# Attention key-tile loop: row sums one key tile later, normalisation moved from the last stage into the attention stage

## The chip, the cores and the metric

The kernel runs on one core of a Trainium2 chip. The metric is the device time of one launch in microseconds (us). The times of the kernel before are the median of three runs.

## The reference

The input x has shape (4, 56, 56, 256): 4 images of T = 3136 tokens with 256 channels. Two layers with residuals are computed:

```python
def _L0_conv_ref(x, w_qkv, w_proj):          # 8 heads of 32 channels
    qkv = jnp.einsum('bhwc,cd->bhwd', x, w_qkv)
    qkv = qkv.reshape(b, h * w, 3, nh, hd).transpose(2, 0, 3, 1, 4)
    q, k, v = (qkv[0], qkv[1], qkv[2])
    attn = jnp.einsum('bnqd,bnkd->bnqk', q * scale, k * scale)
    attn = jax.nn.softmax(attn, axis=-1)
    out = jnp.einsum('bnqk,bnkd->bnqd', attn, v)
    return jnp.einsum('bhwc,cd->bhwd', out, w_proj)

def _L1_conv_ref(x, Wf, bf, Wg, bg, Wh, bh): # attention along each image row
    f, g, h = x @ Wf + bf, x @ Wg + bg, x @ Wh + bh
    attn = jax.nn.sigmoid(jnp.einsum('bhik,bhjk->bhij', f, g))
    return jnp.einsum('bhij,bhjo->bhio', attn, h)

x = x + _L0_conv_ref(_gn(x), L0_conv_w_qkv, L0_conv_w_proj)   # _gn: GroupNorm, 32 groups
x = x + _L1_conv_ref(_gn(x), L1_conv_Wf, ...)
```

## The kernel before

The kernel has three parts, one after the other, with a barrier between them. Each is written by hand as five instruction streams, one for each engine, that meet at semaphores. Nothing is reordered: each engine works through its list, and an instruction whose semaphore has not come holds up everything behind it on that engine.

`part_a` transposes x, normalises it and makes q, k and v in DRAM scratch. The change does not touch it.

`part_b` is the attention over all token pairs. Its work is cut into 56 units: 4 images, 2 groups of 4 heads, 7 blocks of 448 queries (`CW`). A unit runs over `NK` = 25 key tiles of 128 keys. For a key tile n:

- TensorE makes the scores of 4 heads (`score_tile`, L738, 12 matmuls) into PSUM banks of one of two sides, n % 2, and one bank that both sides share.
- ScalarE takes the exponential in two instructions (L884), into a ring `prob` of 8 tiles.
- TensorE multiplies by the values, `LAG` = 2 key tiles later (`weighted_values`, L748), into `out_ps`.
- VectorE adds the probabilities up, elementwise over 4 x 448 columns, into two accumulators `part` (`add_probs`, L781 for the first two sums, L785 for the others): 22 instructions in a unit. The last tile (kt 24) is not added.

A unit is ended inside the next one. `row_sums` (L763, L766) sums the accumulators and the last tile over the partitions with 12 matmuls by ones, into the bank of a side that is just free. It waits for VectorE's last addition. `copy_out` (L791) and `copy_sums` (L796) take both results out on ScalarE, and SyncE stores the undivided attention (L713) and the sums (L716). The place of this among the key tiles is set by `LAG`: `row_sums` stands behind the scores of tile 2, and the scores of tile 3 wait for `sum_copied`.

`part_c` first turns the sums into inverses: they are loaded spread over 128 partitions (`flat`), inverted on VectorE (L1391), stored (L1113) and loaded again, broadcast over the 32 rows of each head (L1074). Then, for each block of 448 tokens (7 in an image): the attention is loaded (L1070), divided on GpSimd (L1309), split in a high and a low part for the matmuls (ScalarE L1244, VectorE L1324), projected on TensorE (L234 to L236, 12 matmuls), and added to x on VectorE (L1337). The second layer follows. The blocks of image b + 1 are projected while the second layer works on image b; those of image 0 come first, alone. A block's slot is one of `AR` = 3.

On data within bounds the branch `fast()` of `part_b` is taken; `exact()` is another branch, for large scores, and does not run here.

Of the kernel before, what the change touches and what calls it, by code (L numbers as in the profile page):

```python
# [38 lines left out]
P = 128  # L39
# [572 lines left out]
def part_b(nc, k, B, d):  # L612
# [4 lines left out]
    LAG = 2  # L617

# [5 lines left out]
    with ExitStack() as ctx:  # L624
# [16 lines left out]
        res = sb("res", [P, 2, 2, CW])  # L641
# [10 lines left out]
        res_stored = [sem(f"res_stored{s}") for s in range(2)]  # L652
# [23 lines left out]
        def loads(sp, per_unit):  # L676
# [16 lines left out]

            def image(b, more):

                first = Turn(sp, U * b)
# [3 lines left out]
                for l in range(U):  # L700
# [6 lines left out]
                    if l == NC:  # L707
# [3 lines left out]
                    g, c = divmod(l, NC)  # L711
# [9 lines left out]
            with sp.Fori(0, B - 1) as i:  # L721
                b = Turn(sp, i)
                image(b, True)
            image(B - 1, False)
            for s in range(2):
                sp.wait_ge(res_stored[s], START + 32 * (U // 2) * B)
# [60 lines left out]
        def copy_out(eng, copy, u, slot, use):  # L787

            eng.wait_ge(res_stored[slot], START + 32 * use)
            eng.wait_ge(pv_done, START + NK * (u + 2))  # L790
            copy(res[:, slot, 0, :], out_ps[:, 0:CW]).then_inc(out_copied, 1)  # L791

        def copy_sums(eng, copy, u, slot, side):

            eng.wait_ge(summed, START + 1 * (u + 2))
            copy(res[:, slot, 1, :], scores[:, 3 * side, 0:CW]).then_inc(sum_copied, 1)  # L796

        with nc.Block() as block:
# [8 lines left out]
            def _(pe):  # L807
                def fast():
# [37 lines left out]
                    row_sums(pe, u - 1, (u - 1) % 2, (NK * u + LAG + 1) % 2, (NK * u - 1) % RING)  # L846
# [604 lines left out]
```

## Time and profile before

| | us |
|---|---|
| median of 3 runs | 3399.72 (3397.36 to 3400.26) |
| the profiled execution's own time | 3397.31 |
| its span, first to last instruction | 3395.6 |
| busy TensorE (matmuls) | 3150.7 (93%) |
| busy VectorE | 2874.0 (85%) |
| busy ScalarE | 2742.9 (81%) |
| busy GpSimd | 177.5 (5%) |
| copy of the first unit's row sums | starts at 385.55 |
| copy of the last unit's row sums | starts at 3014.83 |
| first transfer of the last stage | 3023.07 |
| mean granted TensorE clock | 0.968 |

Part b takes from about 330 to 3017 us, the last stage the rest. Matmuls overlap and their ends are modelled, so that TensorE's share says less than the gaps between its instructions. The rows below show one boundary between units in two forms, and the beginning of the last stage. A row of the timeline gives the start, the length, the engine, the line and the operation of a run of equal instructions, their count, and in brackets how long the engine had been idle before them and what ended that.

### The profile page before, as it was taken

Reading aid. Unit: us, or ns where it says so; the run is one execution under the profiler, and the core shown is the slowest. Engines: PE = TensorE matmul, PEld = TensorE weight load, DVE = VectorE, ACT = ScalarE, POOL = GpSimd, SP = SyncE. Lnnn points to the kernel's source line nnn. Section 1 sums busy time; section 2 is a strip of 40 time slices with the busy share of each in tenths; the row PEclk is TensorE's granted clock in tenths of the full one; section 3 lists DMA queues with packets and bytes.
Section 4 is the critical chain, followed back from the end, with each engine's and each line's share of the span. In section 5 each row is a group of like instructions: output and inputs, shape, how many; then the busy total and the mean of one; then the engine's idle time right before and its main releaser. Section 6 shows DMA issues by size and latency. Waiting matters only on the chain. (4 is left out here: it accounts for less than half of the span.)

```text
span 3395.6 us, 78999 instructions
## 1 busy us (share of the span) xinstructions
PE 3150.7 (93%) x32842; PEld 1486.1 (44%) x32842; DVE 2874.0 (85%) x2058; ACT 2742.9 (81%) x3449; POOL 177.5 (5%) x146
## 2 busy tenths in 40 slices
PE   6998999999999999999999999999999999958988
PEld 5886333333333333333333333333333333327777
DVE  6875988898889988898889988898889888867775
ACT  4555988899888988898899988998889988844443
POOL 2111000000000000000000000000000000013331
PEclk9999999999999999999999999999999999979999
DMA  7778200010011002000200020002000000036552
GB/s 257 285 285 299 83 18 18 28 57 18 18 42 46 15 18 72 21 10 18 75 18 12 15 75 18 18 10 75 18 18 12 15 18 18 12 93 159 152 150 77
DMA packets 129204, 226.42 MB, mean 67 GB/s; under 512 B 10416, under 2 KB 115312, under 8 KB 127856
## 3 DMA queue, kind: packets, MB, share of 16 engines
q1 hardware_dynamic: 128880, 221.74, 20.2%
q8 instruction: 247, 4.05, 0.5%
q14 instruction: 77, 0.63, 0.1%
HBM read 117.87 MB, written 103.83 MB: 65 GB/s over the span
## 5 line engine op out<-in xcount | busy, mean ns | idle before, releaser
L884 ACT ACTIVATE b_prob<-b_scores 128x448 f32<-128x448 f32 (+1 forms) x2800 | 2385.0, 918 | 71.8 <-PE b_scores L738 71.8
L785 DVE TENSOR_TENSOR b_part<-b_part,b_prob 128x1792 f32<-128x1792 f32 x1120 | 2177.5, 2019 | 6.3 <-ACT b_prob L884 0.4
L748 PE MATMUL b_out<-b_prob,b_v_st 128*32 128x448 f32 x11200 | 1344.2, 551 | 0.2 <-ACT b_prob L884 0.2
L738 PE MATMUL b_scores<-b_q_st,b_k_st 32*128 32x448 f32 x16800 | 1235.9, 395 | 11.1 <-DMA b_k_st<-k_scratch 9.8
L738 PEld LDWEIGHTS b_scores<-b_q_st,b_k_st 32*128 32x128 f32 x16800 | 693.6, 183 | 1053.1 <-ACT b_prob L884 926.8
L781 DVE TENSOR_TENSOR b_part<-b_prob 128x1792 f32<-128x1792 f32 x112 | 226.5, 2022 | 286.7 <-ACT b_prob L884 286.7
L748 PEld LDWEIGHTS b_out<-b_prob,b_v_st 128*32 128x32 f32 x11200 | 231.1, 108 | 443.5 <-issue 442.2
L763 PE MATMUL b_scores<-b_part,ones 128*32 128x448 f32 x896 | 136.1, 738 | 116.3 <-issue 110.2
L1309 POOL TENSOR_TENSOR c_att<-c_att,c_inv 128x448 f32<-128x448 f32 x56 | 73.7, 1337 | 2751.2 <-DMA c_inv<-inv_scratch 2751.1
L796 ACT COPY b_res<-b_scores 128x448 f32<-128x448 f32 x56 | 29.8, 532 | 191.0 <-PE b_scores L766 191.0
L763 PEld LDWEIGHTS b_scores<-b_part,ones 128*32 128x32 f32 x896 | 33.8, 127 | 172.9 <-issue 165.6
L234 PE MATMUL a_bank<-a_xn_high,a_w_high 128*128 128x448 f32 x224 | 98.0, 438 | 9.8 <-POOL a_xn_low L487 9.8
L1255 ACT COPY c_y_nat<-c_bank 112x512 f32<-112x512 f32 x56 | 30.4, 588 | 88.8 <-PE c_bank L1160 88.7
L449 ACT ACTIVATE a_parts<-a_bank 128x448 fp32r<-128x448 f32 x112 | 61.1, 545 | 38.3 <-PE a_bank L236 38.2
L234 PE MATMUL c_bank<-c_att_high,c_w_high 128*128 128x448 f32 x112 | 46.2, 412 | 42.9 <-DVE c_att_low L1324 35.4
L530 DVE TENSOR_REDUCE a_item_max<-a_bank 128x1 f32<-128x448 f32 x112 | 69.8, 623 | 17.8 <-PE a_bank L353 17.5
L236 PE MATMUL a_bank<-a_xn_high,a_w_low 128*128 128x448 f32 x224 | 82.9, 370 | 0.0
L541 DVE SCALAR_TENSOR_TENSOR a_parts<-a_bank,a_parts 128x448 fp32r<-128x448 f32 x112 | 69.4, 620 | 15.7 <-ACT a_parts L449 15.3
L235 PE MATMUL a_bank<-a_xn_low,a_w_high 128*128 128x448 f32 x224 | 82.5, 368 | 0.0
L1356 DVE TENSOR_TENSOR c_h_sb<-c_bank,c_bias_h 112x512 f32<-112x512 f32 x56 | 38.5, 690 | 45.4 <-PE c_bank L236 45.3
L461 ACT COPY a_v_st<-a_bank 128x256 f32<-128x256 f32 (+1 forms) x52 | 19.4, 372 | 64.3 <-PE a_bank L236 64.3
L1265 ACT ACTIVATE c_fg<-c_bank,c_bias_fg 32x448 f32<-32x448 f32 x56 | 35.1, 627 | 40.8 <-PE c_bank L236 40.1
(124 smaller groups left out, 2053.7 us busy)
## 6 DMA issues: line engine op xcount, KB each, us to landing
q_scratch<-a_parts SPq DMA_DIRECT2D x56, 448.0 KB, 7.3
k_scratch<-a_parts SPq DMA_DIRECT2D x56, 448.0 KB, 7.2
b_q_st<-q_scratch SPq DMA_DIRECT2D x56, 448.0 KB, 3.5
a_x_in<-in_x SPq DMA_DIRECT2D x28, 448.0 KB, 8.0
xT_scratch<-a_xT SPq DMA_DIRECT2D x4, 3136.0 KB, 10.4
att_scratch<-b_res SPq DMA_DIRECT2D x56, 224.0 KB
c_yT<-xT_scratch SPq DMA_DIRECT2D x28, 448.0 KB, 5.4
c_att<-att_scratch SPq DMA_DIRECT2D x28, 448.0 KB, 4.5
```

Of the source, the lines that this page charges most:

```text
L234: nc.tensor.matmul(out, lh, rh, start=first, stop=False)
L235: nc.tensor.matmul(out, lh, rl, start=False, stop=False)
L236: return nc.tensor.matmul(out, ll, rh, start=False, stop=last)
L530: v.reduce_max(item_max[:, i:i + 1], bank_n[:, 0:CW], AX.X).then_inc(max_taken, 1)
L541: v.scalar_tensor_tensor(out=parts[:, n, 1, :], in0=bank_q[i % 3][:, 0:CW], scalar=SCALE, in1=parts[:, n, 0, :].bitcast(F32), op0=ALU.mult ...
L738: last = nc.tensor.matmul(scores[:, bank_of(side, h), 0:CW], k_st[g][ks][rows, cols], q_st[rows, slot, qs, :], start=n == 0, stop=n == len ...
L748: last = nc.tensor.matmul(out_ps[h * HD:(h + 1) * HD, 0:CW], v_st[g][:, kt, h * HD:(h + 1) * HD], prob[:, ring, h, :], start=kt == 0, stop ...
L763: nc.tensor.matmul(sum_ps[h * HD:(h + 1) * HD], k["ones"][:], part[:, slot, a, h, :], start=a == 0, stop=False)
L781: nc.vector.tensor_tensor(out, prob[:, ring(kt - 1)], prob[:, ring(kt)], ALU.add).then_inc(added, 1)
L785: nc.vector.tensor_tensor(out, out, prob[:, ring(kt)], ALU.add).then_inc(added, 1)
L884: nc.scalar.activation(prob[0:m, n % RING, to, :], scores[0:m, of, 0:CW], ACT.Exp, bias=-SHIFT) \
L1309: nc.gpsimd.tensor_tensor(s, s, inv[:, c % AR, g, :], ALU.mult).then_inc(att_done, 1)
```

## The change

Four things are changed.

1. In part b the row sums of a unit stand one key tile later (`SUMS_AT` = 3): behind the scores of tile 3 of the next unit, in the bank of tile 2's side.
2. The division is done in part b, one unit late. GpSimd's queue issues, for each unit but the last, a store of the 4 x 448 sums to DRAM, a load of them spread over 128 partitions (14 elements in each), and, after VectorE's reciprocal of 128 x 14, a store of the inverses and four broadcast loads of 32 x 448. VectorE inverts in key tile 12 and multiplies the attention block in key tile 20. SyncE stores the finished block after that. The last unit is inverted whole, 128 x 448, at the end (`invert_all`).
3. In the last stage the inversion, the inverse loads and GpSimd's division are gone; ScalarE splits the loaded attention as it comes.
4. The weights of the last stage are loaded and split in two pieces: the projection's first, the others behind the first two blocks.

```diff
+    SUMS_AT = 3
+    INVERT_AT, SCALE_AT = 12, 20
...
+            def store_att(u):
+                b, l = divmod(u, U)
+                g, c = divmod(l, NC)
+                sp.wait_ge(scaled, START + u + 1)
+                sp.dma_start(d["att"][b, g, :, c * CW:(c + 1) * CW], att[:, u % 2, :]).then_inc(att_stored[u % 2], 16)
...
-                    sp.wait_ge(out_copied, START + 1 * (u + 1))
-                    sp.dma_start(d["att"][at(b), g, :, c * CW:(c + 1) * CW], res[:, l % 2, 0, :]) \
-                        .then_inc(res_stored[l % 2], 16)
-                    sp.wait_ge(sum_copied, START + 1 * (u + 1))
-                    sp.dma_start(d["sums"][at(b), g, :, c * CW:(c + 1) * CW], res[0:P:HD, l % 2, 1, :]) \
-                        .then_inc(res_stored[l % 2], 16)
+                    if u:
+                        store_att(u - 1)
...
+        def scale_att(dve, u, slot):
+            dve.wait_ge(out_copied, START + 1 * (u + 1))
+            nc.vector.tensor_tensor(att[:, slot, :], att[:, slot, :], inv[:], ALU.mult).then_inc(scaled, 1)
+        def invert_all(dve, u, slot):
+            dve.wait_ge(sum_copied, START + 1 * (u + 1))
+            dve.wait_ge(scaled, START + 1 * u)
+            nc.vector.reciprocal(inv[:], sums[:]).then_inc(inverted, 1)
+            dve.wait_ge(inverted, START + 1 * (u + 1))
+            scale_att(dve, u, slot)
...
-                            if u and kt == LAG + 1:
+                            if u and kt == SUMS_AT + 1:
                                 pe.wait_ge(sum_copied, START + u)
                             score(n)
-                        if u and kt == LAG:
-                            side = (n + 1) % 2
-                            if u < UNITS:
-                                pe.wait_ge(exps, START + 2 * (NK + n))
-                            row_sums(pe, u - 1, (u - 1) % 2, side, (NK * u - 1) % RING)
+                        if u < UNITS and u and kt == SUMS_AT:
+                            pe.wait_ge(exps, START + 2 * (NK + n))
+                            row_sums(pe, u - 1, (u - 1) % 2, (n + 1) % 2, (NK * u - 1) % RING)
...
                             add_probs(dve, u, u % 2, kt, lambda j: (NK * u + j) % RING)
+                            if u and kt == INVERT_AT:
+                                dve.wait_ge(sums_loaded, 16 * u)
+                                nc.vector.reciprocal(inv_few[:], inv_few[:]).then_inc(inverted, 1)
+                            if u and kt == SCALE_AT:
+                                dve.wait_ge(inv_loaded, 16 * HG * u)
+                                scale_att(dve, u - 1, (u - 1) % 2)
+                    invert_all(dve, UNITS - 1, (UNITS - 1) % 2)
...
+                    for u in range(UNITS - 1):
+                        rows = sums[0:P:HD, :]
+                        pool.wait_ge(sum_copied, START + u + 1)
+                        pool.dma_start(d["sums"][u], rows).then_inc(sums_stored, 16)
+                        pool.wait_ge(sums_stored, 16 * (u + 1))
+                        pool.dma_start(inv_few[:], d["sums"][u].rearrange("h t -> (h t)").rearrange("(p n) -> p n", p=P)) \
+                            .then_inc(sums_loaded, 16)
+                        pool.wait_ge(inverted, START + u + 1)
+                        pool.dma_start(d["inv"][u].rearrange("h t -> (h t)").rearrange("(p n) -> p n", p=P), inv_few[:]) \
+                            .then_inc(inv_stored, 16)
+                        pool.wait_ge(inv_stored, 16 * (u + 1))
+                        pool.wait_ge(scaled, START + u)
+                        for h in range(HG):
+                            pool.dma_start(inv[h * HD:(h + 1) * HD, :], d["inv"][u, h:h + 1].broadcast_to([HD, CW])) \
+                                .then_inc(inv_loaded, 16)
...
-                    for h in range(HG):
-                        src = d["inv"][at(b), :, h:h + 1, s].rearrange("g a t -> a g t")
-                        sp.dma_start(inv[h * HD:(h + 1) * HD, c % AR], src.broadcast_to([HD, G, CW])) \
-                            .then_inc(att_loaded[c], 16)
...
-                def divide(b, c):
-                    pool.wait_ge(att_loaded[c], START + 80 * (b + 1))
-                    for g in range(G):
-                        s = att[:, c % AR, g, :]
-                        nc.gpsimd.tensor_tensor(s, s, inv[:, c % AR, g, :], ALU.mult).then_inc(att_done, 1)
```

The first boundary between units on TensorE (b_part and ones: the row sums; b_k_st: scores of a key tile, 12 matmuls; b_out: values), before:

```order
 L738 MATMUL b_scores<-b_q_st,b_k_st_0 128x448 x8
 L738 MATMUL b_scores<-b_q_st,b_k_st_1 128x448 x4
 L763 MATMUL b_scores<-b_part,ones 32x448 x8
 L766 MATMUL b_scores<-b_prob,ones_last 32x448 x4
 L748 MATMUL b_out<-b_prob,b_v_st 32x448 x4
 L738 MATMUL b_scores<-b_q_st,b_k_st_0 128x448 x8
 L738 MATMUL b_scores<-b_q_st,b_k_st_1 128x448 x4
```

The same place now, from the scores of tile 2 on:

```order
 L747 MATMUL b_scores<-b_q_st,b_k_st_0 128x448 x8
 L747 MATMUL b_scores<-b_q_st,b_k_st_1 128x448 x4
 L757 MATMUL b_out<-b_prob,b_v_st 32x448 x4
 L747 MATMUL b_scores<-b_q_st,b_k_st_0 128x448 x8
 L747 MATMUL b_scores<-b_q_st,b_k_st_1 128x448 x4
 L772 MATMUL b_scores<-b_part,ones 32x448 x8
 L775 MATMUL b_scores<-b_prob,ones_last 32x448 x4
 L757 MATMUL b_out<-b_prob,b_v_st 32x448 x4
```

One more pair of values and scores stands ahead of the sums. On VectorE, a unit after the first now reads (b_part rows: the additions):

```order
 L790 TENSOR_TENSOR b_part<-b_prob 128x1792 x2
 L794 TENSOR_TENSOR b_part<-b_part,b_prob 128x1792 x9
 L956 RECIPROCAL b_inv_few<-b_inv_few 128x14
 L794 TENSOR_TENSOR b_part<-b_part,b_prob 128x1792 x8
 L810 TENSOR_TENSOR b_att<-b_att,b_inv 128x448
 L794 TENSOR_TENSOR b_part<-b_part,b_prob 128x1792 x3
```

Before, a unit was the two rows of additions with 2 and 20 instructions and nothing between them. The first transfers of the last stage on SyncE's queue are now these:

```order
 L1151 DMA c_w_all<-in_L_conv_w_proj 128x2x256
 L1115 DMA c_att<-att_scratch 128x2x448
 L1124 DMA c_yT<-xT_scratch 128x2x448
 L1115 DMA c_att<-att_scratch 128x2x448
 L1124 DMA c_yT<-xT_scratch 128x2x448
 L1132 DMA c_w_all<-in_L_conv_Wf 128x2x32
```

Before, the first load of c_att stood behind 14 others, the last of which waited for the inverses of image 0.

## Rows read from the trace of the kernel before

**Rows 1.** Page, costliest groups: attention's additions (busy, mean ns, idle before)
```profile
L785 DVE TENSOR_TENSOR b_part<-b_part,b_prob 128x1792 f32<-128x1792 f32 x1120 | 2177.5, 2019 | 6.3 <-ACT b_prob L884 0.4
```

**Rows 2.** Waits, 340 to 3015 us: engine, line, releaser: total, times, longest
```profile
ACT b_res L796 <- PE b_scores L766: 191.0, 56, 7.7
```

**Rows 3.** Timeline of ScalarE: first boundary, two in the middle, last two
```profile
385.55 0.53 ACT L796 COPY b_res<-b_scores 128x448 f32<-128x448 f32 x1 [2.20 <-PE b_scores L766]
...
1150.50 0.53 ACT L796 COPY b_res<-b_scores 128x448 f32<-128x448 f32 x1 [4.13 <-PE b_scores L766]
1152.06 40.83 ACT L884 ACTIVATE b_prob<-b_scores 128x448 f32<-128x448 f32 x48 [1.02 <-PE b_scores L738]
1192.77 0.54 ACT L791 COPY b_res<-b_out 128x448 f32<-128x448 f32 x1
...
1197.36 0.53 ACT L796 COPY b_res<-b_scores 128x448 f32<-128x448 f32 x1 [2.42 <-PE b_scores L766]
...
2966.49 0.53 ACT L796 COPY b_res<-b_scores 128x448 f32<-128x448 f32 x1 [4.12 <-PE b_scores L766]
...
3014.83 0.53 ACT L796 COPY b_res<-b_scores 128x448 f32<-128x448 f32 x1 [7.71 <-PE b_scores L766]
```

**Rows 4.** Timeline of VectorE over the unit between those two boundaries
```profile
1153.82 2.03 DVE L781 TENSOR_TENSOR b_part<-b_prob 128x1792 f32<-128x1792 f32 x1 [5.69 <-ACT b_prob L884]
...
1194.66 2.02 DVE L781 TENSOR_TENSOR b_part<-b_prob 128x1792 f32<-128x1792 f32 x1
```

**Rows 5.** Timeline of TensorE at the same two boundaries, the row sums
```profile
1146.29 2.79 PE L763 MATMUL b_scores<-b_part,ones 128*32 128x448 f32 x16 [2.04 <-issue]
...
1194.84 1.71 PE L763 MATMUL b_scores<-b_part,ones 128*32 128x448 f32 x16 [2.04 <-issue]
```

**Rows 6.** Windows over both row sums: PE, PEld, DVE, ACT, POOL; PEclk; DMA
```profile
1194.80:1198.00 3.20, 3.16 (x36) 1.14 (x36) 1.88 (x1) 0.67 (x2) 0.00 (x0) 1.00 0.05 18
1146.20:1151.00 4.80, 4.71 (x32) 1.58 (x32) 1.92 (x1) 0.67 (x2) 0.00 (x0) 0.64 0.04 16
```

**Rows 7.** Groups by shape: the nearest to the operations added on VectorE
```profile
L1324 DVE TENSOR_TENSOR c_att_low<-c_att,c_att_high 128x896 fp32r<-128x896 f32 x28 | 30.3, 1082 | 18.9 <-ACT c_att_high L1244 18.9
L1391 DVE RECIPROCAL c_flat<-c_flat 128x196 f32<-128x196 f32 x4 | 5.5, 1364 | 14.3 <-DMA c_flat<-sums_scratch 14.3
L201 DVE TENSOR_TENSOR c_off<-c_moments,c_mean 128x2 f32<-128x2 f32 x4 | 0.6, 161 | 0.1
```

**Rows 8.** Transfers: KB each, median us from issue to landing
```profile
c_att<-att_scratch SPq DMA_DIRECT2D x28, 448.0 KB, 4.5
out_y<-c_z SPq DMA_DIRECT2D x28, 448.0 KB, 3.4
inv_scratch<-c_flat SPq DMA_DIRECT2D x4, 98.0 KB, 7.9
```

**Rows 9.** Timeline of SyncE: part b's end, the last stage's start
```profile
3015.39 0.53 SPq L716 DMA_DIRECT2D sums_scratch<-b_res  x1
3023.07 0.33 SPq L1101 DMA_DIRECT2D c_flat<-sums_scratch  x1
...
3034.51 1.88 SPq L1074 DMA_DIRECT2D c_inv<-inv_scratch  x4
```

**Rows 10.** Timeline, last stage: TensorE's first and seventh projection
```profile
3044.83 0.71 PE L234 MATMUL c_bank<-c_att_high,c_w_high 128*128 128x448 f32 x1 [30.07 <-DVE c_att_low L1324]
...
3074.12 0.44 PE L234 MATMUL c_bank<-c_att_high,c_w_high 128*128 128x448 f32 x1 [1.53 <-DVE c_yT L1337]
...
3076.62 1.04 PE L1160 MATMUL c_bank<-ident,c_yT 128*112 128x128 f32 x8
```

**Rows 11.** Waits, 3010 to 3396 us
```profile
PE c_bank L234 <- DVE c_att_low L1324: 35.4, 5, 30.1
```

**Rows 12.** Timeline: a GpSimd pair of divisions and the VectorE instruction beside it
```profile
3183.27 3.22 POOL L1309 TENSOR_TENSOR c_att<-c_att,c_inv 128x448 f32<-128x448 f32 x2
...
3182.85 1.50 DVE L1329 TENSOR_TENSOR c_yn_low<-c_yn,c_yn_high 128x896 fp32r<-128x896 f32 x1 [1.44 <-ACT c_yn_high L1249]
```

More of the change, by code:

```diff
@@ L640, in part_b @@
         part = sb("part", [P, 2, 2, HG, CW])
-        res = sb("res", [P, 2, 2, CW])
+        att = sb("att", [P, 2, CW])
+        sums = sb("sums", [P, CW])
+        inv_few = sb("inv_few", [P, HG * CW // P])
+        inv = sb("inv", [P, CW])
         run_max = prob[:, RING - 1]
@@ L651, in part_b @@
         summed, sum_copied, out_copied = sem("summed"), sem("sum_copied"), sem("out_copied")
-        res_stored = [sem(f"res_stored{s}") for s in range(2)]
+        inverted, scaled = sem("inverted"), sem("scaled")
+        sums_stored, sums_loaded, inv_stored, inv_loaded = [ctx.enter_context(nc.semaphore("b_" + name)) for name in (
+            "sums_stored", "sums_loaded", "inv_stored", "inv_loaded")]
+        att_stored = [sem(f"att_stored{s}") for s in range(2)]
         max_read, max_all, shifted, gate = sem("max_read"), sem("max_all"), sem("shifted"), sem("gate")
@@ L787, in copy_out, with copy_sums @@
         def copy_out(eng, copy, u, slot, use):
-            eng.wait_ge(res_stored[slot], START + 32 * use)
+            eng.wait_ge(att_stored[slot], START + 16 * use)
             eng.wait_ge(pv_done, START + NK * (u + 2))
-            copy(res[:, slot, 0, :], out_ps[:, 0:CW]).then_inc(out_copied, 1)
-        def copy_sums(eng, copy, u, slot, side):
+            copy(att[:, slot, :], out_ps[:, 0:CW]).then_inc(out_copied, 1)
+        def copy_sums(eng, copy, u, side):
             eng.wait_ge(summed, START + 1 * (u + 2))
-            copy(res[:, slot, 1, :], scores[:, 3 * side, 0:CW]).then_inc(sum_copied, 1)
+            copy(sums[:], scores[:, 3 * side, 0:CW]).then_inc(sum_copied, 1)
+        def scale_att(dve, u, slot):
[7 more added lines that the diff above has]
+            scale_att(dve, u, slot)
         with nc.Block() as block:
@@ L962, in unit @@
                         copy_out(dve, v.tensor_copy, u, slot, use)
-                        copy_sums(dve, v.tensor_copy, u, slot, 1)
+                        copy_sums(dve, v.tensor_copy, u, 1)
+                        invert_all(dve, u, slot)
                     dve.sem_inc(added, ADDS)
@@ L987, in _ @@
                 ok = pool.value_load(k["bounded"][0:1, 0:1])
-                with pool.If(ok < 1):
+                with pool.If(ok > 0):
+                    fast()
+                with pool.Else():
                     exact()
@@ L1030, in part_c @@
         bias_h = sb("bias_h", [TW, 2, C])
-        w_loaded = sem("w_loaded")
+        wp_loaded, w_loaded = sem("wp_loaded"), sem("w_loaded")
         x_loaded = [sem(f"x_loaded{c}") for c in range(NC)]
         att_loaded = [sem(f"att_loaded{c}") for c in range(NC)]
-        sums_loaded = [sem(f"sums_loaded{b}") for b in range(B)]
         w_split = sem("w_split")
-        inv_done, att_done = sem("inv_done"), sem("att_done")
         att_split_high, att_split = sem("att_split_high"), sem("att_split")
         yn_split_high, yn_split = sem("yn_split_high"), sem("yn_split")
-        inv_stored = [sem(f"inv_stored{b}") for b in range(B)]
         p_done, y_done, normed = sem("p_done"), sem("y_done"), sem("normed")
@@ L1088, in store, with load_rest @@
                     sp.dma_start(out_tok[at(b), :, c * TPC:(c + 1) * TPC, :], z[:, c % 2]).then_inc(z_stored[c % 2], 16)
+                def load_rest():
+                    sp.dma_start(w_all[:, :, FG:FG + CK], Wf.rearrange("(h p) n -> p h n", p=P)).then_inc(w_loaded, 16)
+                    sp.dma_start(w_all[:, :, FG + CK:H_], Wg.rearrange("(h p) n -> p h n", p=P)).then_inc(w_loaded, 16)
+                    sp.dma_start(w_all[:, :, H_:], Wh.rearrange("(h p) n -> p h n", p=P)).then_inc(w_loaded, 16)
+                    sp.dma_start(bias_fg[0:CK], bf.rearrange("(p a) -> p a", a=1)).then_inc(w_loaded, 16)
+                    sp.dma_start(bias_fg[CK:], bg.rearrange("(p a) -> p a", a=1)).then_inc(w_loaded, 16)
+                    for e in range(2):
+                        sp.dma_start(bias_h[:, e, :], bh.rearrange("(a n) -> a n", a=1).broadcast_to([TW, C])) \
+                            .then_inc(w_loaded, 16)
                 def image(b, more):
@@ L1284, in _ @@
                         split_att(0, c)
+                    if c == 3:
+                        act.wait_ge(w_loaded, START + 16 * 7)
+                        nc.scalar.copy(w_high[:, :, FG:], w_all[:, :, FG:]).then_inc(w_split, 1)
                     if c >= 2:
```

85 lines of the change are left out of this document (30 added, 55 removed).

## Prediction, made before the run

> **What bounds the kernel now.** Three quarters of the time is part b, so I read its timeline first, engine by engine, at the boundaries between units. The share of busy time says little: TensorE shows 93%, ScalarE 81%, VectorE 85%, and any of them could be the bound. The gaps decide.
>
> VectorE has 22 additions in a unit, 2019 ns each by the group [rows 1]. In the unit between 1153.82 and 1194.66 it makes 21 of them without a gap: 40.84 us, 1.945 from start to start [rows 4]. ScalarE makes 24 key tiles in the same unit from 1152.06 to 1192.77, 40.71 us, 1.696 a tile [rows 3]. So inside a unit VectorE needs 1.945 a tile and ScalarE 1.70: VectorE falls behind, and its last addition ends well after the exponential that it needs. The row sums wait for that addition. Then comes a chain in which nothing else moves. The period from copy to copy is a closed loop:
>
> - copy of the sums to the next exponential: 1150.50 to 1152.06, 1.56 (the copy frees the bank, then scores);
> - that exponential to the first addition that had waited: 1.76, to 1153.82 [rows 3, 4];
> - 21 additions: 40.84;
> - last addition to the row sums: 0.18, to 1194.84 [rows 5];
> - row sums to the copy: 2.52, to 1197.36.
>
> The sum is 46.86, the measured 1197.36 - 1150.50. After the last addition of a unit VectorE has one addition of the next unit at hand (the sum of tiles 0 and 1) and then waits, 5.69 us at 1153.82 [rows 4], because tile 3 cannot be scored before the sums are copied.
>
> There are two kinds of boundary. At 1194.84 the first 16 row-sum records take 1.71 us at a granted clock of 1.00; at 1146.29 they take 2.79 in a window with a clock of 0.64, a mix of the full 2.4 GHz and the lower level of 1.2 GHz [rows 5, 6]. ScalarE waits 2.42 in the first kind and 4.13 in the second, 1.71 apart [rows 3]. In both TensorE had been idle 2.04 us before them. The waits total 191.0 over 56 boundaries, the longest 7.7 being the last [rows 2]: 183.3 = 2.42 x + 4.13 (55 - x) gives x = 25.6, so some 29 or 30 of the 55 are slow. The mean period is (2966.49 - 385.55) / 54 = 47.80 us [rows 3].
>
> **The attention loop after the change.** Three edits meet here.
>
> Sums one tile later. TensorE now scores tile 3 ahead of the sums, so ScalarE exponentiates it during them and VectorE has a second addition (tiles 2 and 3) at hand. The loop then holds 20 additions after the waiting exponential in place of 21: -1.945. The other four terms stay: the wait for `sum_copied` stands before tile 4, and queued behind it on TensorE are only tile 4's scores and what follows, as tile 3's were.
>
> VectorE's new work. The multiplication of 128x448 stands between the additions, all on the loop. From 1082 ns for 896 elements and 2019 for 1792 [rows 7, 1] it is 613 ns by line; back to back an addition costs 0.074 less than its length, so 0.54. The reciprocal of 128x14: 161 ns is the floor of a tiny operation and 1364 the cost of 196 elements [rows 7], by line (14/196) 0.25, less the overlap 0.2. Bounds: 0.16 to 1.36. I add +0.74.
>
> The fast period becomes 46.86 - 1.945 + 0.74 = 45.66. Does ScalarE take over the bound? From the exponential of tile 4 it has 23 tiles (39.01), the copy of the output (0.54 at most [rows 3]) and tile 2's exponentials (1.76): 41.3 at most. VectorE's side is 1.76 + 38.90 + 0.74 = 41.4. Only just: VectorE still decides, and any saving on it beyond 0.2 would be worth nothing here.
>
> The slow boundaries. TensorE will score tile 3 at about 40.1 after the loop's start and finish at 41.0, and the sums begin at 41.6. Its idle time falls from 2.04 us to about 0.6. The lower clock was seen in row sums that followed the 2.04 gap; I expect none after 0.6, and all periods fast. Bound on the other side: all 30 stay slow, +51 us.
>
> Sum: the first boundary's tile 4 would start at 387.6, being 1.2 earlier than now; 54 periods of 45.66 lead to 2853.2; then 1.76 + 38.90 + 0.74 + 0.18, and the last row sums as now, from 3010.79 to 3014.83 (4.04), as TensorE is idle ahead of them still. The copy comes at 2898.8 in place of 3014.83: **-116 us**.
>
> The waits that are added on VectorE (`sums_loaded` at tile 12, `inv_loaded` at tile 20): everything of the loop is queued behind them. The first has from the copy to the end of ten additions, some 1.56 + 1.76 + 17.5 = 20.8 us for a store and a load of 7 KB. The second has 8 additions, 15.6 us, for a store of 7 KB and four loads. The nearest rows: a store of 98 KB of inverses lands in 7.9 [rows 8]; four c_inv loads take 1.88 to issue [rows 9] and some 4.5 to land, as c_att of four times their size [rows 8]. Together 14.3 with far larger transfers: it fits, by 1.3 us at worst. GpSimd's queue issues no transfer in this trace, so its own issue time is the open part; five issues would have to cost over 0.26 us each more than SyncE's 0.47 to break this worst case. I take no stall.
>
> The Trainium skill (DMA: Bandwidth & Descriptors, Anatomy of one DMA) puts a transfer of this queue at about 2.0 us plus bytes / 436e3. By that estimate the second round trip is near 5 us, and the cover is three times what is needed; no run so far shows it.
>
> SyncE now waits for `scaled` ahead of each store, until tile 20. Behind it stands the load of q for the unit after next, whose slot is free only at the unit's end anyway. Cost 0.
>
> **The tail of part b.** After the last copy comes the reciprocal of 128x448: by line from 161 and 1364 ns, 2.9 us, then the multiplication 0.6, then a store of 224 KB in place of 7 KB. The 448 KB store lands in 3.4 [rows 8]; between 0 and 3.4 I take 0.7 more than now. With two handovers of 0.1 that is +4.4. Part c starts with some nine semaphores fewer; I give 1.0 back. Net **+3.4** (2 to 6).
>
> **The last stage.** Now the first transfer is at 3023.07 and the first projection at 3044.83, 21.8 later: sums, inverse, store, inverse loads, division [rows 9, 10]. After: weights issue 0.47, c_att lands 4.5 later [rows 8], ScalarE's split and VectorE's, each by VectorE's 1.08 [rows 7], handovers 0.2: 7.3. **-14.5.**
>
> From the first to the last projection's end it takes 3076.62 - 3044.83 = 31.8 for 7 blocks [rows 10]. TensorE's own work is 2.50 for a projection (3074.12 to 3076.62) and 1.04 for transposes: 3.5, and what spaces the blocks now is SyncE's queue with four inverse loads in each, and the division. I take 3.7 a block: 4.8 for the first, five of 3.7, 2.5: 25.8. **-6.0** (bounds 0 and -7).
>
> For the later images, TensorE waits 35.4 - 30.1 = 5.3 us in four places for the split attention [rows 11], behind a division. I take **-4.0** (0 to -5.3).
>
> **Sum.** -116.0 + 3.4 - 14.5 - 6.0 - 4.0 = -137.1. Against the profiled execution's own 3397.3: 3260.2. The median lies 2.4 above that execution: **3263 us**, 4.0% faster.
>
> **The rivals.**
>
> *The clock stays low in some row sums.* For it: fast and slow boundaries now have the same 2.04 gap, so the gap alone does not decide. Against: inside a unit, where TensorE has no such gap, no row sums and no loss are seen. Half of the slow ones left: +26, all: +51, so 3289 to 3314. Chance 0.11.
>
> *The round trip of the inverses is late.* VectorE then stops in front of the multiplication with the whole loop behind it. Each us costs 54 us; at 1 us 3317, at 2 us 3371, and from 2.5 us on the whole gain is gone. Against it: the cover of 15.6 above. Chance 0.08.
>
> *GpSimd's transfers hold up VectorE (the one that ends slower).* GpSimd's division takes 3.22 us as a pair beside a VectorE subtraction, and that takes 1.50 in place of the 1.09 to 1.10 that its like costs alone (c_att_low, 1082 ns) [rows 12, 7]: 0.42 us more. If each of the seven transfers that GpSimd issues in a unit cost an addition as much, the loop grows by 2.9 us, 54 x 2.9 = 158, and the time is 3421. It decides from 0.36 us each. Against it: the row shows computing instructions of GpSimd, not transfers. The Trainium skill (SBUF — State Buffer, Who interferes with whom) says that a VectorE instruction with two SBUF inputs contends with a GpSimd instruction that reads SBUF, not with one that only writes; the row agrees with the first half, and by the second half a descriptor write costs these additions nothing. Chance 0.07.
>
> *The change doesn't do what it says in the loop*: if something else than VectorE's last addition held the sums, moving them would gain nothing, and the 0.74 would be lost: +40 - 21, about 3418. The closed sum of 46.86 speaks against it. Chance 0.02.
>
> **How the numbers follow.** My forecast 0.72, with an own range of 3243 to 3284 (the period by 0.3 either way is 16 us, the last stage and tail 8). Range 3238 to 3318: it takes in the clock rival and the mildest late round trip. Two runs of this kernel can be told apart by about 0.2%. Faster 0.90: the forecast, the clock, most of the late round trips. Same 0.02. Slower 0.08.
>
> **What would show it.** Right: the copies of the sums 45.6 to 45.8 us apart, all alike; ScalarE's wait before them 1.0 to 1.2 in place of 2.42 and 4.13; TensorE's gap ahead of the sums under 1 us and the clock 1.00 there; VectorE idle once in a unit, about 2 us ahead of tile 4's addition, and never before the reciprocal or the multiplication; the first projection 7 us after the last stage's first transfer. Wrong: periods that still alternate by 1.7; a wait of VectorE for b_inv; additions longer than 2019 ns.

## The result, and the profile after

The changed kernel takes 3252.28 us in the median of 4 runs (3249.07 to 3254.93), the kernel before, on the same chip, 3398.54. The ratio is 0.957, with an interval from 0.955 to 0.959: 4.3% faster. The forecast was 3263, its range 3238 to 3318. Run once more beside other kernels, the changed kernel took 3253.71 (3251.57 to 3256.81), ratio 0.9575 (0.9562 to 0.9588).

The page of the changed kernel, busy times, the granted clock, the additions and the copies of the sums:

```profile
span 3248.3 us, 78672 instructions
...
PE 3099.2 (95%) x32842; PEld 1470.3 (45%) x32842; DVE 2894.9 (89%) x2167; ACT 2744.3 (84%) x3450; POOL 306.1 (9%) x475
...
PEclk9999999999999999999999999999999999989999
...
L794 DVE TENSOR_TENSOR b_part<-b_part,b_prob 128x1792 f32<-128x1792 f32 x1120 | 2183.0, 2014 | 117.5 <-ACT b_prob L904 111.8
...
L805 ACT COPY b_sums<-b_scores 128x448 f32<-128x448 f32 x56 | 29.8, 532 | 52.8 <-PE b_scores L775 52.8
```

The span is 147.3 us shorter (3395.6 before). The additions last 2014 ns where they lasted 2019 [rows 1]. The idle time ahead of the copies of the sums was 191.0 in total [rows 2] and is 52.8. VectorE's busy share rose from 85% to 89%.

The waits between 345 and 2880 us (total, times, longest):

```profile
DVE b_part L794 <- ACT b_prob L904: 111.8, 56, 2.3
ACT b_sums L805 <- PE b_scores L775: 44.8, 55, 1.2
```

In this stretch, VectorE never waits for the sums that were loaded or for `b_inv`: no such line exists. It waits once in a unit, 2.0 us, for the exponential of tile 4.

One unit in the timeline, all engines (start, length, what ended the idle time before):

```profile
1109.18 4.00 DVE L790 TENSOR_TENSOR b_part<-b_prob 128x1792 f32<-128x1792 f32 x2
1109.33 0.19 PEld L772 LDWEIGHTS b_scores<-b_part,ones 128*32 128x32 f32 x8 [0.35 <-ACT b_prob L904]
1109.36 1.71 PE L772 MATMUL b_scores<-b_part,ones 128*32 128x448 f32 x16
1111.93 0.53 ACT L805 COPY b_sums<-b_scores 128x448 f32<-128x448 f32 x1 [0.81 <-PE b_scores L775]
1112.75 0.58 POOL L1009 DMA_DIRECT2D sums_scratch<-b_sums  x1 [21.01 <-ACT b_sums L805]
1113.45 39.14 ACT L904 ACTIVATE b_prob<-b_scores 128x448 f32<-128x448 f32 x46 [0.98 <-PE b_scores L747]
1115.21 17.70 DVE L794 TENSOR_TENSOR b_part<-b_part,b_prob 128x1792 f32<-128x1792 f32 x9 [2.03 <-ACT b_prob L904]
...
1132.83 0.23 DVE L956 RECIPROCAL b_inv_few<-b_inv_few 128x14 f32<-128x14 f32 x1
1133.35 0.55 POOL L1014 DMA_DIRECT2D inv_scratch<-b_inv_few  x1 [16.50 <-DVE b_inv_few L956]
1135.31 1.99 POOL L1019 DMA_DIRECT2D b_inv<-inv_scratch  x4 [1.41 <-DMA inv_scratch<-b_inv_few]
1148.39 0.62 DVE L810 TENSOR_TENSOR b_att<-b_att,b_inv 128x448 f32<-128x448 f32 x1
1154.74 4.03 DVE L790 TENSOR_TENSOR b_part<-b_prob 128x1792 f32<-128x1792 f32 x2
1154.92 1.71 PE L772 MATMUL b_scores<-b_part,ones 128*32 128x448 f32 x16
1157.49 0.53 ACT L805 COPY b_sums<-b_scores 128x448 f32<-128x448 f32 x1 [0.79 <-PE b_scores L775]
```

The loop closes as it did before. Copy to the next exponential 1.52, exponential to the waiting addition 1.76, that addition to the one after the unit's last 39.53, to the row sums 0.18, to the copy 2.57: together 45.56, which is 1157.49 - 1111.93. The row-sum records take 1.71 us as at the fast boundary of before [rows 5]. The idle time before their weights is 0.35, and the TensorE records show none.

The window over the second row sums has a granted clock of 1.00, the full 2.4 GHz (columns as in [rows 6]); the one over the first has 1.00 too:

```profile
1154.70:1158.00 3.30, 3.30 (x40) 1.13 (x32) 3.30 (x3) 2.24 (x3) 0.00 (x0) 1.00 0.02 5
```

The start of part b, its end and the last stage:

```profile
382.94 0.53 ACT L805 COPY b_sums<-b_scores 128x448 f32<-128x448 f32 x1 [0.69 <-PE b_scores L775]
...
2890.78 0.53 ACT L805 COPY b_sums<-b_scores 128x448 f32<-128x448 f32 x1 [8.02 <-PE b_scores L775]
...
2891.34 2.95 DVE L816 RECIPROCAL b_inv<-b_sums 128x448 f32<-128x448 f32 x1 [4.59 <-ACT b_sums L805]
...
2903.15 0.40 SPq L1151 DMA_DIRECT2D c_w_all<-in_L_conv_w_proj  x1
...
2909.57 0.71 PE L234 MATMUL c_bank<-c_att_high,c_w_high 128*128 128x448 f32 x1 [18.92 <-DVE c_att_low L1347]
...
2935.70 1.03 PE L1189 MATMUL c_bank<-ident,c_yT 128*112 128x128 f32 x8
```

The row at 2935.70 stands behind the seventh projection, as the one at 3076.62 did before. With the rows of before [rows 3, 9, 10] these split the 147.3 us:

| stretch | before | after | difference |
|---|---|---|---|
| span's start to the first copy of sums | 385.55 | 382.94 | -2.6 |
| first to last copy | 2629.28 | 2507.84 | -121.4 |
| last copy to the last stage's first transfer | 8.24 | 12.37 | +4.1 |
| that transfer to the first projection | 21.76 | 6.42 | -15.3 |
| first to last projection's end | 31.79 | 26.13 | -5.7 |
| the rest | 318.98 | 312.60 | -6.4 |

The last three rows of the table belong to three edits at once: the division gone, the inverse loads gone, the weights in two pieces. No run separates them.

### The profile page after: what moved, and what is told of

Its sections match the earlier page's. It is cut to its first block and busy times, and to the rows that moved or that the text cites. A ratio compares the mean times of both kernels' runs of the same rounds, so it can differ in the third digit from the quotient of the medians.

```text
span 3248.3 us, 78672 instructions
## 1 busy us (share of the span) xinstructions
PE 3099.2 (95%) x32842; PEld 1470.3 (45%) x32842; DVE 2894.9 (89%) x2167; ACT 2744.3 (84%) x3450; POOL 306.1 (9%) x475
## 5 line engine op out<-in xcount | busy, mean ns | idle before, releaser
L794 DVE TENSOR_TENSOR b_part<-b_part,b_prob 128x1792 f32<-128x1792 f32 x1120 | 2183.0, 2014 | 117.5 <-ACT b_prob L904 111.8
L1009 POOL DMA_DIRECT2D sums_scratch<-b_sums x55 | 32.4, 590 | 1179.8 <-ACT b_sums L805 1179.8
L1014 POOL DMA_DIRECT2D inv_scratch<-b_inv_few x55 | 30.2, 549 | 963.1 <-DVE b_inv_few L956 942.2
L1019 POOL DMA_DIRECT2D b_inv<-inv_scratch x220 | 109.2, 502 | 92.0 <-DMA inv_scratch<-b_inv_few 84.8
L772 PE MATMUL b_scores<-b_part,ones 128*32 128x448 f32 x896 | 97.2, 550 | 5.5 <-DVE b_part L794 4.7
L805 ACT COPY b_sums<-b_scores 128x448 f32<-128x448 f32 x56 | 29.8, 532 | 52.8 <-PE b_scores L775 52.8
```

The costliest lines, as they stand in the source:

```text
L772: nc.tensor.matmul(sum_ps[h * HD:(h + 1) * HD], k["ones"][:], part[:, slot, a, h, :], start=a == 0, stop=False)
L794: nc.vector.tensor_tensor(out, out, prob[:, ring(kt)], ALU.add).then_inc(added, 1)
L1019: pool.dma_start(inv[h * HD:(h + 1) * HD, :], d["inv"][u, h:h + 1].broadcast_to([HD, CW])) \
```

## Experiments

### The sums later, and nothing else

On the kernel before:

```diff
     LAG = 2
+    SUMS_AT = 3
-                            if u and kt == LAG + 1:
+                            if u and kt == SUMS_AT + 1:
-                        if u and kt == LAG:
+                        if u and u < UNITS and kt == SUMS_AT:
...
-                        if u and kt == LAG:
+                        if u and kt == SUMS_AT:
```

> The kernel before with one edit: the row sums stand behind the scores of tile 3 in place of tile 2. Division and last stage are as before. Theory (the period is a closed loop; one addition of 1.945 leaves it, then ScalarE's side bounds it; the short gap ahead of the sums keeps the clock high): all 54 periods equal, 45.3 to 45.5 us, against 46.86 and 48.56 in turn before; kernel 3264 to 3268 us, about -132. Rival (the gain of the change lies in the division that moved, not in the sums): 3390 to 3400. Rival (the clock's loss belongs to the row sums themselves): periods alternate by 1.7, 3290 to 3320.

Measured: 3272.19 us (3271.00 to 3274.85), ratio 0.9624 (0.9608 to 0.9640). ScalarE's timeline, and VectorE's beside it:

```profile
1068.13 0.53 ACT L797 COPY b_res<-b_scores 128x448 f32<-128x448 f32 x1 [0.69 <-PE b_scores L767]
1113.60 0.53 ACT L797 COPY b_res<-b_scores 128x448 f32<-128x448 f32 x1 [0.68 <-PE b_scores L767]
...
1112.95 2.03 DVE L782 TENSOR_TENSOR b_part<-b_prob 128x1792 f32<-128x1792 f32 x1 [0.58 <-ACT b_prob L885]
...
1116.90 9.96 DVE L786 TENSOR_TENSOR b_part<-b_part,b_prob 128x1792 f32<-128x1792 f32 x5 [1.93 <-ACT b_prob L885]
```

The copies are 45.47 apart, within the expectation, and between two units no slow boundary is left. So the later sums alone bring 127 of the 146 us. VectorE now waits twice in a unit, 0.58 and 1.93: it has slack, and the bound has gone to ScalarE's side. By VectorE's loop alone the period would have been 46.86 - 1.945 = 44.9. The time is 4 us above the expected range, and that lies in the last stage, which the edit does not touch: from its first transfer to the span's end it takes 376.4 us where it took 372.5, and `c_yn_low`, a VectorE instruction that can meet GpSimd's division there, takes 1763 ns on average where it took 1560.

### The division moved, and nothing else

The changed kernel with `SUMS_AT = 2`.

> The changed kernel with the row sums put back behind tile 2; the division stays in the attention stage and the last stage is the new one. Theory: VectorE's two added instructions lie on the loop: fast period 46.86 + 0.65 = 47.5, slow ones 1.7 more again because the gap ahead of the sums is back near 2 us; attention stage slower than before by 54 x 0.65 = 35 us if the share of slow boundaries stays, the last stage faster by some 23: 3395 to 3425 us. If no boundary is slow: 3360. Rival (the moved division is what gains): 3290 or less.

Measured: 3414.36 us (3413.78 to 3414.72), ratio 1.0043 (1.0026 to 1.0059): slower by 0.4%, inside the expected range. Two boundaries in TensorE's timeline, then a window at a third:

```profile
1007.75 3.21 PE L772 MATMUL b_scores<-b_part,ones 128*32 128x448 f32 x16 [2.66 <-ACT b_prob L904]
...
1107.30 1.71 PE L772 MATMUL b_scores<-b_part,ones 128*32 128x448 f32 x16 [2.65 <-ACT b_prob L904]
```

```profile
1057.50:1062.00 4.50, 3.83 (x24) 1.29 (x28) 2.50 (x2) 0.12 (x1) 0.00 (x0) 0.62 0.00 0
```

The fast periods are 47.50, 0.64 more than 46.86: VectorE's two new operations in full. Most of the slow ones are 49.75 to 49.82, 2.3 more than the fast ones where it had been 1.7. From the first to the last copy it takes 2668.8 us, 39.5 more than before. Behind the last copy 22 of it come back. The division alone is a small loss; it pays only because moving the sums made room on VectorE. In the window the granted clock is 0.62 with no transfer under way. The two gaps ahead of the row sums are alike, 2.66 and 2.65, and the 16 records behind them take 3.21 us once and 1.71 once.

### TensorE kept busy ahead of the sums

On the kernel before, ahead of `row_sums`, eight matmuls whose result is overwritten:

```diff
+                            if u < UNITS:
+                                for r in range(2):
+                                    for h in range(HG):
+                                        nc.tensor.matmul(scores[h * HD:(h + 1) * HD, 3 * side, 0:CW], k["ones_last"][:],
+                                                         prob[:, (NK * u - 1) % RING, h, :], start=True, stop=True)
                             row_sums(pe, u - 1, (u - 1) % 2, side, (NK * u - 1) % RING)
```

> The kernel before with 8 matmuls more at each boundary, on TensorE ahead of the wait for VectorE's last addition; they fill most of the 2.04 us gap, and what they write is overwritten by the row sums. Theory (the slow boundaries come from TensorE's idle gap): all periods 46.9 us, ScalarE waits 2.4 before each copy of sums, kernel 3398.5 - 30 x 1.7 = about 3347. Rival (the low clock comes from the row sums themselves or from something periodic that has nothing to do with the gap): periods still alternate, 3395 to 3400. Should the fillers themselves run at the lower clock they end after VectorE and the kernel gets slower, 3400 to 3450.

Measured: 3342.44 us (3341.62 to 3349.77), ratio 0.9839 (0.9822 to 0.9855). TensorE's timeline and two of ScalarE's copies:

```profile
1080.73 1.71 PE L845 MATMUL b_scores<-b_prob,ones_last 128*32 128x448 f32 x16
1082.58 1.71 PE L763 MATMUL b_scores<-b_part,ones 128*32 128x448 f32 x16
...
1085.11 0.53 ACT L796 COPY b_res<-b_scores 128x448 f32<-128x448 f32 x1 [2.38 <-PE b_scores L766]
...
1131.93 0.53 ACT L796 COPY b_res<-b_scores 128x448 f32<-128x448 f32 x1 [2.38 <-PE b_scores L766]
```

More work on TensorE makes the kernel 1.6% faster. All spacings but the last are 46.81 to 46.83, the row-sum records take 1.71 us at each of these boundaries, the wait is 2.38 as at the fast boundary of before, and the 4.13 of the slow one is gone. So without TensorE's idle time ahead of the row sums no boundary is slow: the idle time is needed for the loss. That it does not decide alone, the two kinds of boundary behind the same 2.04 us had shown. This measures that share by itself: 57 of the 127 us that the later sums bring.

### VectorE less and more loaded

The multiplication at tile 20 replaced by a copy of 128x2 (the attention of all units but the last stays undivided):

```diff
-                                scale_att(dve, u - 1, (u - 1) % 2)
+                                dve.wait_ge(out_copied, START + u)
+                                nc.vector.tensor_copy(few[:], inv[:, 0:2]).then_inc(scaled, 1)
```

> The changed kernel with VectorE's multiplication of 128x448 in tile 20 replaced by a copy of 128x2 (all units but the last stay undivided). This takes about 0.45 us off VectorE's side of the loop. Theory (ScalarE's side is only 0.1 to 0.2 shorter than VectorE's): period from 45.56 to 45.38 or so, kernel about -10 us, 3242. Rival (VectorE alone bounds the loop): period 45.1, kernel -24, 3228.

And one multiplication more at the same place:

```diff
+                                nc.vector.tensor_tensor(spare[:], inv[:], inv[:], ALU.mult).then_inc(spared, 1)
                                 scale_att(dve, u - 1, (u - 1) % 2)
```

> The changed kernel with one VectorE multiplication of 128x448 more in tile 20, into a tile nobody reads. Theory (VectorE's side decides upwards): period 45.56 + 0.54 = 46.1, kernel +29 us, 3281. Rival (VectorE has slack in its 2 us idle time): period unchanged, 3252.

Measured: 3248.27 us without it, 3284.79 with two. These two and the kernels of the next two sections ran once each, on a chip on which the kernel before took 3404.63, 6 us more than on the chip of the result. So their spacings say more than their times. The copies without it, then with two:

```profile
1067.36 0.53 ACT L806 COPY b_sums<-b_scores 128x448 f32<-128x448 f32 x1 [0.74 <-PE b_scores L776]
1112.85 0.53 ACT L806 COPY b_sums<-b_scores 128x448 f32<-128x448 f32 x1 [0.74 <-PE b_scores L776]
```

```profile
1077.47 0.53 ACT L807 COPY b_sums<-b_scores 128x448 f32<-128x448 f32 x1 [1.35 <-PE b_scores L777]
1123.56 0.53 ACT L807 COPY b_sums<-b_scores 128x448 f32<-128x448 f32 x1 [1.35 <-PE b_scores L777]
```

Upwards the price is full: 46.10 against 45.56, +0.54, the multiplication's share worked out for the prediction. Downwards the loop gains only 0.07 and stops at 45.49, neither the 45.1 of VectorE alone nor the 45.38 worked out for ScalarE's side, and next to the 45.47 that the sums moved alone had shown. VectorE's side decides in the changed kernel, by less than 0.1 us.

### The round trip too late

`INVERT_AT, SCALE_AT = 12, 14`: the multiplication comes two additions after the reciprocal.

> The changed kernel with the multiplication in tile 14 in place of tile 20. In the changed kernel the inverses land some 6.1 us after the reciprocal; only two additions, 3.9 us, then stand between. Theory (a late round trip stops VectorE with the whole loop behind it): VectorE waits about 2.2 us in each unit ahead of the multiplication, period 47.7, kernel +118, about 3370. Rival (the idle time at the boundary absorbs it): period 45.6, 3252.

Measured: 3425.38 us (one run), 172 more than the changed kernel, where I had expected some 118: a miss. VectorE's timeline, then TensorE's at two other boundaries, and the window over the first of these:

```profile
1131.68 0.23 DVE L956 RECIPROCAL b_inv_few<-b_inv_few 128x14 f32<-128x14 f32 x1
...
1137.75 0.62 DVE L810 TENSOR_TENSOR b_att<-b_att,b_inv 128x448 f32<-128x448 f32 x1 [2.03 <-DMA b_inv<-inv_scratch]
...
720.69 3.21 PE L772 MATMUL b_scores<-b_part,ones 128*32 128x448 f32 x16 [3.58 <-issue]
...
1108.21 1.71 PE L772 MATMUL b_scores<-b_part,ones 128*32 128x448 f32 x16 [3.36 <-issue]
```

```profile
720.00:726.00 6.00, 5.31 (x40) 1.88 (x44) 4.46 (x3) 0.53 (x1) 0.25 (x1) 0.72 0.00 0
```

Reciprocal to ready inverses is 6.1 us (1131.68 to 1137.75) with GpSimd's five transfers in it. The changed kernel gives it 15.6, so more than 9 us of cover are spare. The mean spacing is (3065.3 - 386.7) / 55 = 48.70. VectorE's waits for `b_inv` come to 139.9 us over the 55 units, 2.54 each where 2.2 was expected, and 45.56 + 2.54 = 48.10: they land on the loop in full. The other 0.60 a unit, 33 us, is read unit by unit (spacing less 45.56 less the unit's own wait). In 40 units 0.1 to 0.7 is left, 6 us in all, and the row sums run in 1.71 us. In the other 15, the last unit among them, it is 1.2 to 2.4, 27 us in all, and their row sums ran wholly or in part at the lower clock (3.58 us idle and 0.72 in the window above). So a stall of VectorE brings TensorE's idle time back, and with it the slow boundaries, but not at each: behind 3.36 us of idle time the records took 1.71.

### GpSimd kept computing in the last stage

The changed kernel with two multiplications of 128x448 on GpSimd, into a tile that nothing reads, in each block where it used to divide:

```diff
+                            for g in range(G):
+                                nc.gpsimd.tensor_tensor(idle_out[:, g, :], idle[:, g, :], idle[:, 1 - g, :], ALU.mult).then_inc(worked, 1)
```

> The changed kernel, where in the last stage GpSimd makes two multiplications of 128x448 for each block of the next image, on tiles nobody else uses, in the places where it divided before. Theory (part of the last stage's gain is that GpSimd no longer slows VectorE): four normalisations of 128x448 right after the first rstd take 3.3 us in place of 1.8, the residual or low-part instructions beside GpSimd 1.5 in place of 1.1, kernel +2 to +6 us. Rival (no contention): both lengths as in the changed kernel, +0.

Measured: 3261.3 us (one run). The first normalisation, in VectorE's and GpSimd's timeline of this kernel:

```profile
2946.61 2.36 POOL L1336 TENSOR_TENSOR c_idle_out<-c_idle 128x448 f32<-128x448 f32 x2
2946.77 3.30 DVE L226 TENSOR_SCALAR c_yn<-c_yT,c_mean,c_rstd 128x448 f32<-128x448 f32 x4 [0.97 <-POOL c_rstd L221]
```

VectorE at the same place in the changed kernel, and in the kernel before, where GpSimd's division of 2.36 us began 0.15 us ahead of it:

```profile
2941.16 1.78 DVE L226 TENSOR_SCALAR c_yn<-c_yT,c_mean,c_rstd 128x448 f32<-128x448 f32 x4 [0.97 <-POOL c_rstd L221]
```

```profile
3082.08 3.30 DVE L226 TENSOR_SCALAR c_yn<-c_yT,c_mean,c_rstd 128x448 f32<-128x448 f32 x4 [0.96 <-POOL c_rstd L221]
```

Four normalising instructions take 3.30 us beside GpSimd's pair and 1.78 without it, and 3.30 again once GpSimd computes there, with data that concern nobody. This is contention between the two engines. The Trainium skill (SBUF — State Buffer, Who interferes with whom) counts this kind of VectorE instruction among those that can take the pair of ports shared with GpSimd; the trace agrees, with 1.78 against 3.30. The last stage, from its first transfer to the span's end, takes 350.0 us (3258.4 - 2908.41) against 345.1 (3248.3 - 2903.15). Other kernels with the new last stage and GpSimd idle in it lie between 343 and 348, so the 5 us are likely and not certain. What is certain is the length of the instructions.

### The sums at tile 4

The changed kernel with `SUMS_AT = 4`. By VectorE's loop the period should fall again.

> The changed kernel with the row sums one key tile later still, behind tile 4. Theory: VectorE's side falls by 1.945 to 43.6, but ScalarE's side (exponential of the tile whose bank the sums take, sums, copy, scores, next exponential) stays where it is: period 45.38, kernel -10 us, 3242. Rival (VectorE alone bounds): period 43.6, kernel -105, 3147.

Measured: 3260.33 us (3257.99 to 3262.59), ratio 0.9593 (0.9580 to 0.9606), with the changed kernel beside it at 0.9575. ScalarE's and VectorE's timeline:

```profile
1114.52 3.43 ACT L904 ACTIVATE b_prob<-b_scores 128x448 f32<-128x448 f32 x4 [0.33 <-PE b_scores L747]
1118.88 0.53 ACT L805 COPY b_sums<-b_scores 128x448 f32<-128x448 f32 x1 [0.93 <-PE b_scores L775]
...
1116.28 2.03 DVE L790 TENSOR_TENSOR b_part<-b_prob 128x1792 f32<-128x1792 f32 x1 [0.40 <-ACT b_prob L904]
...
1122.15 3.96 DVE L794 TENSOR_TENSOR b_part<-b_part,b_prob 128x1792 f32<-128x1792 f32 x2 [1.92 <-ACT b_prob L904]
```

The expectation missed: the kernel is 6.6 us slower than the changed one beside it, not 10 faster. The spacing is 45.70, not 45.38, and VectorE again waits twice. To tell whether VectorE still decides here, the same kernel without the multiplication (as above, a copy of 128x2 in its place):

> The changed kernel with the row sums at tile 4 and with the multiplication at tile 20 replaced by a copy of 128x2 (the attention of all units but the last stays undivided). Two theories of why tile 4 gave 45.70 instead of 45.38. If ScalarE's and TensorE's side decides there (exp of tile 3 waits for scores that stand behind values(0), and the sums wait for that exp), taking 0.54 us off VectorE changes nothing: spacing 45.65 to 45.75, about 3258 to 3262, and ScalarE's wait before the sum copy does not change. If VectorE's side decides, spacing falls by 0.3 to 0.5, to 45.2 to 45.4, about 3235 to 3245.

```profile
1072.89 0.53 ACT L806 COPY b_sums<-b_scores 128x448 f32<-128x448 f32 x1 [0.93 <-PE b_scores L776]
1118.59 0.53 ACT L806 COPY b_sums<-b_scores 128x448 f32<-128x448 f32 x1 [0.93 <-PE b_scores L776]
```

Spacing 45.70 and wait 0.93, both unchanged; 3259.14 us (one run). VectorE doesn't decide there. ScalarE's and TensorE's side has a period of its own, and it is 0.21 longer with the sums at tile 4 than at tile 3 (45.70 against the 45.49 of the kernel without the multiplication). ScalarE's wait ahead of the copy holds 0.19 of it, 0.93 against 0.74. That the sums stand behind the exponential of tile 3 there is what the order of the code suggests; no run isolates it.

### Loading the last stage's weights later

Wf, Wg, Wh and the biases are issued behind block 3 of the last stage instead of block 1, and split two blocks later:

```diff
-                    if c == 1:
+                    if c == 3:
                         load_rest()
...
-                    if c == 3:
+                    if c == 5:
                         act.wait_ge(w_loaded
...
-                    if c == 4:
+                    if c == 6:
                         split_w(slice(FG
```

First with the sums at tile 4:

> As the kernel before this one, and in the last stage the weights of the second layer are loaded behind block 3 in place of block 1 and split two blocks later, so that they do not stand in front of the loads of blocks 2 and 3 (ScalarE waited 5.3 us for block 2 in the changed kernel). Theory: -10 from the loop and -2 to -3 from the first image, 3239 to 3241.

Measured: 3257.64 us (3255.47 to 3258.69), 2.7 less than the kernel beside it. Then with the sums at tile 3:

> The changed kernel with only one thing moved: the last stage's loads of Wf, Wg, Wh and the biases are issued behind the activations of block 3 instead of block 1, and their split is two blocks later. In the version with the sums at tile 4 this took about 2.7 us off. Theory (nothing in the attention matters to it): the same 2 to 3 us here, 3250.5 to 3251.5 where the unaltered changed kernel had 3253.7, a ratio to the kernel before of about 0.9567 instead of 0.9575, with the attention's spacing at 45.56 as before. Rival (that difference was scatter between two kernels): no difference, within 1 us.

Measured: 3251.46 us (3250.77 to 3256.44), ratio 0.9566 (0.9552 to 0.9579). The changed kernel's two ratios are 0.9569 and 0.9575, inside that interval. Its last stage is not shorter in the profiled execution: 3254.4 - 2907.59 = 346.8 against 345.1. The same loads with the sums at tile 4 gave 343.1, but of the two kernels with sums at tile 4 and the loads as they were, one has 347.9 and the other 345.2, so that the stage scatters by as much as was to be gained. No gain can be claimed, and none of these kernels beats the changed one by what a measurement can tell.

## Why the prediction held, step by step

The time came out inside the range, and the mechanism of the loop is the one that was forecast. Not every step held.

**VectorE's loop decides, and is closed.** Held. The sum of five terms gives 45.56, measured 45.56, against 45.66 forecast. The 0.10 lie in VectorE's stretch of 20 additions, reciprocal and multiplication, which took 39.53, where 38.90 + 0.74 had been taken. The reciprocal of 128x14 took 0.23 us, at the lower end of its bounds.

**All periods fast, the clock at its upper level.** Held: the windows show 1.00, the copies stand alike, 45.56 apart (of the first 54 spacings two have 45.8 and 45.9; nothing explains them). Only the last unit's row sums, which stand 4.71 us behind the work before them, took 3.08 us; the prediction had kept their time as it was. The filler run shows that no boundary is slow without the gap, which the trace of before could not. What decides at which boundaries the clock falls when there is a gap stays open.

**ScalarE takes over just beyond.** Held, tighter than said. The prediction put the margin at 0.2, though its own two sums, 41.40 and 41.31 at most, are 0.09 apart; the run without the multiplication gives 0.07.

**ScalarE's wait before the copy 1.0 to 1.2.** Missed: 0.8. The gap ahead of the sums is 0.35 and not 0.6, since TensorE scores tile 3 later than I placed it: behind the values of tile 0, which wait 0.65 for the output's copy. It costs nothing.

**The attention loop, -116.0.** Mis-sized: -124.0 from last copy to last copy (3014.83 to 2890.78). Of the 8.0, 4.7 are the shorter period, 0.3 the last unit, 1.2 the first boundary, where I had placed tile 4 too late; 1.95 are no effect of the change: part b's first load was issued that much earlier in this execution. In the second profile of the changed kernel the first copy stands 3 us later, at 385.9.

**The tail, +3.4.** Measured +4.1. The reciprocal of 128x448 took 2.95 (forecast 2.9), the multiplication 0.62. From the store's issue to the last stage's first transfer it took 8.2 us where it had taken 7.7, 0.5 more; the forecast's two terms for this stretch, +0.7 for the larger store and -1.0 for fewer semaphores, no run separates.

**The last stage's start, -14.5, and the first image's projections, -6.0.** Measured -15.3 and -5.7. The sizes came out; which of the edits of the last stage brought how much isn't shown.

**The later images, -4.0.** Measured -6.4 for all that follows. The step asked only for TensorE's waits for the split attention. It left out that the same division also slowed VectorE, which is likely the other 2.4, though no run measures that share to less than the scatter of the stage: `c_yn_low` took 1560 ns on average before, 1121 after, and 1390 with GpSimd kept busy. The prediction had the row for this contention [rows 12] and used it for a rival only, as a possible loss, not as a loss that the change takes away.

**The round trip.** Held: 6.1 us by the late-multiplication run, cover 15.6. The rival's price of 54 us for each us was too low: 2.54 us of wait cost 172, some 68 for each, as slow boundaries come back with it. The estimate worked out from the Trainium skill (DMA: Bandwidth & Descriptors, Anatomy of one DMA) was near 5 for the round trip; for a single transfer that page's rule gives 2.0 us for 7 KB and 2.1 for 56 KB, and the trace agrees within 0.3, with 1.7 to 2.0 and 2.2 from issue to landing.

**GpSimd's transfers hold up VectorE.** Refuted: 2014 ns an addition with seven transfers a unit, 2019 without.

**The clock stays low.** Refuted at 0.35 us of idle time, and at 0.55 in the kernel with two multiplications. It came back in the two kernels whose gaps were longer again, at some of their boundaries.

The loop's -4.7 and the later images' -2.4 are the larger parts of what separates 3263 from 3252; the earlier start of this execution is 2. Nearly all of these misses go the same way, so the hit isn't one of errors that cancelled.

## What to carry to other kernels

When one engine falls behind inside a loop and a handover waits for its last piece, write the loop as a closed sum from handover to handover and look what could run in its shadow: moving the handover one step later took 127 us off here without removing any work. Then compute the period of the next engine as well, since further moves and savings are worth only the distance to it (0.07 us here). Count idle time of TensorE ahead of short dense work as a cost of its own: by the clock it cost 1.7 us at a slow boundary of the kernel before and 2.3 with the division alone, and filling it with useless matmuls paid.

## What the runs showed of the hardware

- The granted clock fell in part of the row sums that followed 2.04 to 5.60 us of idle time, and in none that followed 0.35 or 0.55. The gap alone doesn't tell which: 2.65 and 2.66 us ended at either level with the division alone, and with the late round trip 3.36 us were followed by row sums at full speed.
- GpSimd's queue: 0.50 to 0.59 us on average for an issue, 1.7 to 2.2 us to land for 7 and 56 KB (rows below), with no effect seen on VectorE's additions of 128x1792 (2014 ns against 2019). GpSimd's computing is another matter: 1.78 became 3.30 us for VectorE's normalisation.
- A reciprocal takes 0.23 us for 128x14 and 2.95 for 128x448: with 1.36 for 128x196 [rows 7] that is 6.2 to 6.3 ns for each further element of a partition.

The transfers of GpSimd's queue in the changed kernel, KB each and median us from issue to landing:

```profile
b_inv<-inv_scratch POOLq DMA_DIRECT2D x220, 56.0 KB, 2.2
sums_scratch<-b_sums POOLq DMA_DIRECT2D x55, 7.0 KB, 1.7
```
